# Delta-rule attention with a quantised feed-forward block: both batch rows in one inversion step, weights quantised inside the first turn, full blocks in the down product

### What does this kernel compute?

```python
def ref(x, W_qkvz, W_ba, conv_w, ..., W_out, w_gate, w_up, w_down):
    q, k, v, z = split(x @ W_qkvz)                  # 8 heads of 128 each
    q, k, v = silu(causal_depthwise_conv(q, k, v))  # 4 taps
    beta, g = sigmoid(b), -exp(A_log) * softplus(a + dt_bias)   # b, a = split(x @ W_ba)
    # gated delta rule, chunk by chunk, q and k normalised
    tri = tril((k * beta) @ k.T * decay, -1)
    Tm = inverse(eye + tri)
    v_n = Tm @ (v * beta) - (Tm @ (k * beta * exp(g))) @ S
    out = (q * exp(g)) @ S + (q @ k.T * decay) @ v_n
    S = S * exp(g_last) + (k * exp(g_last - g)).T @ v_n
    x = layernorm(x + (rmsnorm(out) * silu(z)) @ W_out)
    # fp4_linear quantises both operands in blocks of 16 and multiplies
    h = silu(fp4_linear(x, w_gate)) * fp4_linear(x, w_up)       # 256 -> 704
    return layernorm(x + fp4_linear(h, w_down))                 # 704 -> 256
```

### Which lines change?

The inversion takes the 16 matrices of both batch rows in one step per size, so that P and XX hold 128 products of 32x32 tiles, as the trace counts them, instead of 64 twice as often, and P32 stands once; XX, W and the inverse have room for both rows. X32, P64 and X64 stay one step for each row, some of them side by side. The feed-forward weights are loaded in ten pieces, quantised by VectorE and turned by TensorE (steps wl, wq, wt) among the steps of the first turn and of the stretch before it, and the large projection weights come in four parts inside the loop. The last block of the down product, 64 rows before, is padded to 128 with zeros. The products of gate and mask go straight into E, which the decay product reads, instead of a buffer gm with two halves; so they wait until the turn before has read E. In chains of small VectorE steps the wait moves from behind each step to ahead of the next. All lists of ORDER are new; TensorE's and SyncE's are shown.

```diff
 
 ORDER = {
     "PE": """
-        kt.0.0@4 vt.0.0@2 kk.0.1@3 kt.0.1@1 z.1.1@6 vt.0.1@3 xT+1@7 decay.3@0 ba+1@7 conv.0+1@2 P.0.2@3 conv.1+1@5
-        kq.0.0@1 conv.2+1@0 ks.0.0@7 qs.0.0@4 conv.3+1@6 XX.0.2@1 conv.4+1@3 P.0.4@4 conv.5+1@5 conv.6+1@2 xq.0-1@1
-        ks.0.1@6 XX.0.4@1 gate.0.0-1@4 P.0.8@1 sumsq.0.0+1@4 kq.0.1@7 XX.0.8@1 conv.7+1@0 P.0.16@1 sumsq.0.1+1@5
-        conv.8+1@6 gate.0.1-1@7 XX.0.16@4 conv.9+1@1 xq.1-1@5 up.0.0-1@3 P32.0@0 up.0.1-1@7 X32.0@5 conv.10+1@0
-        conv.11+1@3 P64.0@4 conv.12+1@2 kk.1.0@5 X64.0@6 conv.13+1@4 kk.1.1@1 y.0.0@7 qs.0.1@6 sumsq.1.0+1@3 ds.0.0@1
-        o.0.0@0 y.0.1@2 conv.14+1@6 o.0.1@5 vt.1.0@2 conv.15+1@1 kt.1.0@3 P.1.2@0 gate.1.0-1@7 XX.1.2@2 ds.0.1@5
-        conv.16+1@0 hq.0.0-1@4 conv.17+1@2 P.1.4@3 sumsq.1.1+1@6 vt.1.1@7 kq.1.0@1 sumsq.2.0+1@3 XX.1.4@4 gate.1.1-1@5
-        hT.0.0@4 P.1.8@1 conv.18+1@0 ks.1.0@4 up.1.0-1@6 hq.0.1-1@1 conv.19+1@2 XX.1.8@5 hT.0.1@3 conv.20+1@7 up.1.1-1@4
-        conv.21+1@5 qs.1.0@3 gsum+1@1 sumsq.2.1+1@4 conv.22+1@6 P.1.16@0 conv.23+1@1 XX.1.16@0 down.0-1@4 P32.1@5
-        qs.1.1@7 kq.1.1@0 X32.1@3 proj.0@2 decay.0+1@3 hq.1.0-1@7 sumsq.3.0+1@4 P64.1@0 hq.1.1-1@3 sumsq.3.1+1@2
-        decay.1+1@5 X64.1@7 ks.1.1@0 y.1.0@4 down.1-1@6 decay.2+1@7 y.1.1@3 o.1.0@1 o.1.1@6 ds.1.0@3 kt.1.1@4 z.0.0+1@1
-        z.0.1+1@2 z.1.0+1@6 hT.1.0@0 ds.1.1@1 hT.1.1@3 kk.0.0+1@5 proj.1@6""",
+        hq.1.0-2@5 wt.5@5 decay.2@2 hq.1.1-2@1 ds.1.0-1@0 z.0.0@1 down.1-2@3 kk.0.0@4 kk.0.1@3 hT.1.0-1@2 ds.1.1-1@5
+        hT.1.1-1@1 decay.3@0 wt.6@6 proj.1-1@7 kk.1.0@5 kk.1.1@2 kq.0.0@6 kt.0.0@5 z.0.1@0 xT+1@3 z.1.0@4 ba+1@1
+        conv.0+1@3 conv.1+1@4 wt.7@7 z.1.1@6 P.2@0 qs.0.0@6 conv.2+1@2 conv.3+1@1 conv.4+1@7 XX.2@3 conv.5+1@5 wt.8@6
+        vt.0.0@4 P.4@0 vt.0.1@1 conv.6+1@3 XX.4@0 qs.0.1@4 conv.7+1@2 P.8@0 kq.0.1@5 conv.8+1@1 wt.9@4 XX.8@6 conv.9+1@5
+        xq.0-1@0 P.16@4 gate.0.0-1@7 gsum+1@0 XX.16@4 wt.10@2 kt.0.1@3 wt.11@5 up.0.0-1@6 gate.0.1-1@5 wt.0+1@2 P32@0
+        xq.1-1@3 up.0.1-1@7 ks.0.0@6 X32.0@2 X32.1@4 sumsq.0.0+1@6 ks.0.1@1 vt.1.0@5 conv.10+1@0 P64.0@2 P64.1@4 X64.0@7
+        conv.11+1@2 y.0.0@3 y.0.1@7 ds.0.0@3 conv.12+1@7 wt.1+1@4 gate.1.0-1@1 conv.13+1@3 sumsq.0.1+1@0 o.0.0@4
+        conv.14+1@5 hq.0.0-1@0 hq.0.1-1@1 sumsq.1.0+1@6 conv.15+1@0 o.0.1@4 sumsq.1.1+1@2 ds.0.1@7 vt.1.1@1 up.1.0-1@4
+        wt.2+1@4 conv.16+1@3 kt.1.0@7 conv.17+1@6 conv.18+1@5 conv.19+1@4 sumsq.2.0+1@2 qs.1.0@7 X64.1@3 gate.1.1-1@6
+        wt.3+1@2 up.1.1-1@0 conv.20+1@7 sumsq.2.1+1@2 conv.21+1@6 kq.1.0@4 hT.0.0@5 kt.1.1@2 hT.0.1@0 ks.1.0@1
+        sumsq.3.0+1@4 decay.0+1@3 qs.1.1@5 ks.1.1@4 proj.0@1 sumsq.3.1+1@3 conv.22+1@6 kq.1.1@2 y.1.0@5 y.1.1@3
+        decay.1+1@5 conv.23+1@4 o.1.0@0 wt.4+1@0 o.1.1@7 down.0-1@3""",
...
     "SP": """
-        load+1 store-2""",
+        wl.2 wl.3 wl.4 wl.5 wl.6 wl.7 wl.8 store-2 wl.9 wl.0+1 load+2 wl.1+1""",
 }
...
+        def chunk(c):
+
+            rows, shape = (WP, [2, C]) if c < 8 else (P, [1, I])
+            cols = shape[0] * shape[1]
+            home = (hh[:, 0:I] if c % 2 == 0 else sg[:, :, :].rearrange("p a c -> p (a c)"))[0:rows, 0:cols]
+            return home, rows, cols
...
+
+            def wqkvz(i):
+                for k in range(CB):
+                    sp.dma_start(wq[:, k, :].rearrange("p (h d) -> p h d", d=HD)[:, :, i * D:(i + 1) * D],
+                                 W_qkvz[k * P:(k + 1) * P, :].rearrange("p (h d) -> p h d", d=HD)[:, :, i * D:(i + 1) * D]
+                                 ).then_inc(wqkvz_loaded[i], 16)
+
             for t, kind, at, _ in program(ORDER["SP"]):
                 par = t % 2
+                if kind == "load" and t == 1:
+                    for i in range(4):
+                        wqkvz(i)
+                    sp.dma_start(wo[:, :, :], W_out.rearrange("(h d) c -> d h c", d=D)).then_inc(wo_loaded, 16)
+                    sp.dma_start(nw[:, :], norm_weight.rearrange("(d o) -> d o", o=1)).then_inc(wo_loaded, 16)
...
+                elif kind == "wl":
+
+                    c, = at
+                    home, rows, cols = chunk(c)
+                    hold.wait_ge(filled["wt"].sem, max(c - 1, 0))
+                    if c < 8:
+                        src = (w_gate, w_up)[c // 4].rearrange("(i p) c -> p i c", p=WP)[:, 2 * (c % 4):2 * (c % 4) + 2, :]
+                        dst = home.rearrange("p (i c) -> p i c", i=2)
+                    else:
+                        src, dst = w_down[(c - 8) * P:(c - 7) * P, :], home
+                    sp.dma_start(dst, src).then_inc(w_loaded[c % 2], 16)
...
                     g, = at
                     hold.wait_ge(*gm_ready.at(t, g + 1))
                     for n in range(G):
-                        last = pe.matmul(ps[:, n * P:(n + 1) * P], gm[:, g % 2, n, :], upper, start=True, stop=True)
+                        last = pe.matmul(ps[:, n * P:(n + 1) * P], E[:, g * G + n, :], upper, start=True, stop=True)
...
                 elif kind == "P":
 
-                    if rest[0] == LEVELS[0]:
-                        hold.wait_ge(*first_X.at(t, b + 1))
+                    if at[0] == LEVELS[0]:
+                        hold.wait_ge(*first_X.at(t, 1))
                     else:
-                        hold.wait_ge(*empty(t, "XX", b, rest[0] // 2))
+                        hold.wait_ge(*empty(t, "XX", at[0] // 2))
+                    for u in range(U):
+                        for q in quads:
+                            last = pe.matmul(ps[q, wide(u)], MK[q, u, q], XX[q, 1, u, :], start=True, stop=True)
+                elif kind == "XX":
+
+                    if at[0] != LEVELS[0]:
+                        hold.wait_ge(*turned.at(t, LEVELS.index(at[0])))
+                    hold.wait_ge(*empty(t, "P", at[0]))
+                    for u in range(U):
+                        for q in quads:
+                            last = pe.matmul(ps[q, wide(u)], XX[q, 0, u, :], W[q, u, :], start=True, stop=True)
+                elif kind == "P32":
+
+                    hold.wait_ge(*empty(t, "XX", LEVELS[-1]))
+                    for u in range(U):
+                        for lo, hi in (quads[0:2], quads[2:4]):
+                            last = pe.matmul(ps[hi, wide(u)], MK[lo, u, hi], XX[lo, 1, u, :], start=True, stop=True)
+                elif kind == "X32":
...
                 elif kind == "hq":
                     hold.wait_ge(*quant.at(t, 10 * (b + 2)))
                     for i in range(3 * rest[0], 3 * rest[0] + 3):
-                        rows = P if i < IT - 1 else ILAST
-                        last = pe.transpose(ps[0:rows, (i % 3) * P:(i % 3 + 1) * P], hh[:, i * P:i * P + rows], ident)
+                        last = pe.transpose(ps[:, (i % 3) * P:(i % 3 + 1) * P], hh[:, i * P:(i + 1) * P], ident)
                 elif kind == "down":
+                    hold.wait_ge(*empty(0, "wt", 11))
                     hold.wait_ge(*empty(t, "hq", b, 1))
                     for i in range(IT):
-                        rows = P if i < IT - 1 else ILAST
-                        last = pe.matmul(ps[:, 0:C], hqT[0:rows, i, :], wd[0:rows, i, :], start=(i == 0), stop=(i == IT - 1))
+                        last = pe.matmul(ps[:, 0:C], hqT[:, i, :], wd[:, i, :], start=(i == 0), stop=(i == IT - 1))
                 last.then_inc(filled[kind].sem, 1)
+
+            def weight(n, ps):
+                c = n if n < 8 else 8 + (n - 8) // 2
+                home, rows, cols = chunk(c)
+                hold.wait_ge(w_step, 10 * (c + 1))
+                if n < 8:
+                    for i in range(2):
+                        for k in range(CB):
+                            to, at = (k * 2 + i) * WP, i * C + k * P
+                            last = pe.transpose(ps[:, to:to + WP], home[:, at:at + P], ident[0:WP, 0:WP])
+                else:
+                    for i in range(4) if n % 2 == 0 else range(4, IT):
+                        wide = P if i < IT - 1 else ILAST
+                        last = pe.transpose(ps[0:wide, i % 4 * P:(i % 4 + 1) * P], home[:, i * P:i * P + wide], ident)
+                last.then_inc(filled["wt"].sem, 1)
...
                     g, = at
                     hold.wait_ge(*gate_step.at(t, GATE_STEPS))
-                    hold.wait_ge(*filled["decay"].at(t, g - 1))
-                    pool.tensor_tensor(gm[:, g % 2, :, :], bc(strict, [P, G, P], 1), bc(gate[:, g * G:(g + 1) * G], [P, G, P]),
+                    for x in ("kk", "kq", "kt"):
+                        hold.wait_ge(*empty(t - 1, x, g // NG, g % NG))
+                    pool.tensor_tensor(E[:, g * G:(g + 1) * G, :], bc(strict, [P, G, P], 1), bc(gate[:, g * G:(g + 1) * G], [P, G, P]),
                                        ALU.mult).then_inc(gm_ready.sem, 1)
...
+            def weight(kind, at):
+                if kind == "wo":
+                    dve.wait_ge(wo_loaded, 32)
+                    dve.tensor_scalar(wo[:, :, :], wo[:, :, :], nw[:, 0:1], None, ALU.mult).then_inc(wo_ready, 1)
```

(177 more changed lines are left out.)

295 lines of the change are left out of this document (118 added, 177 removed).

### What does the profiler show before the change?

How to read it: one execution, slowest core, us unless ns; L and a number is a source line. 1 busy time by engine, 2 the same in 40 slices (tenths; PEclk the granted TensorE clock), 3 DMA queues, 4 the chain that set the end, 5 groups by cost and what they waited for, 6 DMA issues and landing times.

```text
span 3833.7 us, 136243 instructions
## 1 busy us (share of the span) xinstructions
PE 3683.7 (96%) x58148; PEld 3025.8 (79%) x58148; DVE 2718.9 (71%) x7473; ACT 2298.6 (60%) x7523; POOL 1085.2 (28%) x971
## 2 busy tenths in 40 slices
PE   2999999999999999999999999999999999999985
PEld 1788888888888888888888888888888888888874
DVE  5767777777767777767877667877767877767753
ACT  1666666666666666666666666666666666666641
POOL 0222322232322232322232322232322233322222
PEclk9999999999999999999999999999999999999997
DMA  2000000000000000000000000000000000000000
GB/s 87 2 5 8 7 2 8 8 8 8 8 2 8 8 8 8 8 3 8 8 8 8 8 7 4 8 8 8 8 8 3 8 8 8 8 8 3 8 5 6
DMA packets 25024, 33.26 MB, mean 9 GB/s; under 512 B 4963, under 2 KB 23779, under 8 KB 24163
## 3 DMA queue, kind: packets, MB, share of 16 engines
q1 hardware_dynamic: 24418, 24.54, 2.0%
HBM read 16.15 MB, written 8.39 MB: 6 GB/s over the span
## 4 chain that ended last, share of the span: by engine, by line
PE 83%; DVE 12%; issue 1%; POOL 1%; ACT 1%; DMA 0%; DVEq 0%; POOLq 0%; ACTq 0%
PE bank L522 15%; PE bank L668 9%; PE bank L654 6%; PE bank L567 5%; PE bank L627 5%; PE bank L679 5%; PE bank L551 4%; PE bank L592 4%; PE bank L584 3%; PE bank L529 3%; PE bank L645 3%; PE bank L639 3%; PE bank L633 3%; DVE qk L925 3%; PE bank L545 2%; PE bank L620 2%
## 5 line engine op out<-in xcount | busy, mean ns | idle before, releaser
L522 PE MATMUL bank<-xT,wq 128*128 128x262 f32 x3072 | 833.9, 398 | 12.6 <-DVE qk L925 9.9
L925 DVE SCALAR_TENSOR_TENSOR qk<-bank,cw,qk 128x256 f32<-128x256 f32 x1536 | 639.3, 474 | 49.0 <-ACT qk L700 45.4
L522 PEld LDWEIGHTS bank<-xT,wq 128*128 128x128 f32 x3072 | 536.1, 191 | 91.0 <-DVE qk L925 13.9
L344 POOL TENSOR_TENSOR qy<-qy,qm 128x704 f32<-128x704 f32 (+1 forms) x96 | 148.5, 1547 | 1610.3 <-DVE qm L342 1610.3
L925 DVE SCALAR_TENSOR_TENSOR vv<-bank,cw,vv 128x256 f32<-128x256 f32 x768 | 333.0, 477 | 205.1 <-ACT vv L700 201.4
L668 PE MATMUL bank<-wgu,xqT 128*128 128x352 f32 x1024 | 361.1, 476 | 1.2 <-DVE hh L1097 0.7
L1051 DVE SCALAR_TENSOR_TENSOR vt<-bank,eg,vt 128x128 f32<-128x128 f32 x512 | 143.5, 343 | 215.0 <-PE bank L627 215.0
L742 ACT ACTIVATE bank<-bank 128x128 f32<-128x128 f32 x1024 | 275.3, 270 | 32.4 <-PE bank L529 28.8
L700 ACT ACTIVATE vt<-bank,nk 128x128 f32<-128x128 f32 x512 | 146.2, 370 | 215.8 <-PE bank L575 215.8
L567 PE MATMUL bank<-qk 128*128 128x128 f32 x2048 | 272.4, 276 | 1.5 <-DVE ks L1032 1.5
L627 PE MATMUL bank<-S,qk 128*128 128x128 f32 x2048 | 272.3, 279 | 0.0
(11 more groups left out here) (164 smaller groups left out, 7802.6 us busy)
## 6 DMA issues: line engine op xcount, KB each, us to landing
xin<-in_L_attn_x_dram SPq DMA_DIRECT2D x32, 256.0 KB, 2.9
out_dram<-x SPq DMA_DIRECT2D x32, 256.0 KB, 3.2
wq<-in_L_attn_W_qkvz_dram SPq DMA_DIRECT2D x2, 2048.0 KB
wo<-in_L_attn_W_out_dram SPq DMA_DIRECT2D x1, 1024.0 KB
qk<-in_L_ffn_w_down_dram SPq DMA_DIRECT2D x1, 704.0 KB
qk<-in_L_ffn_w_gate_dram SPq DMA_DIRECT2D x1, 640.0 KB
qk<-in_L_ffn_w_up_dram SPq DMA_DIRECT2D x1, 640.0 KB
cst<-in_constants_dram SPq DMA_DIRECT2D x1, 272.0 KB
```

Source lines behind the costliest of these rows:

```text
L522: last = pe.matmul(ps[:, 0:NB * (HALO + P)], wq[:, k, col:col + D], xT[:, par, k, :, :], start=(k == 0), stop=(k == CB - 1))
L925: dve.scalar_tensor_tensor(out=a, in0=src[:, :, k:k + P], scalar=cw[:, j, k:k + 1], in1=a, op0=ALU.mult, op1=ALU.add).then_inc(conv_tapped ...
```

### How fast was the old version?

| what | value |
|---|---|
| time, median of 3 runs | 3832.14 us (3829.78 to 3836.74) |
| the profiled execution's own time | 3835.51 us |
| its span in the trace | 3833.7 us |
| TensorE products busy | 3683.7 us, 96% |
| TensorE weight loads busy (overlap the products) | 3025.8 us, 79% |
| VectorE busy | 2718.9 us, 71% |
| ScalarE busy | 2298.6 us, 60% |
| GpSimd busy | 1085.2 us, 28% |
| chain that ended last | 83% TensorE, 12% VectorE |
| first convolution product starts | 79.22 us |
| P of size 2 of batch row 1 starts, in two turns that follow each other | 2004.09 and 2118.52 us |

### Faster or slower?

Slower: a run takes 2.2% more time than it did.

The changed kernel takes 3917.34 us (median, 3908.98 to 3924.27), against 3833.79 before in the same comparison: 1.0218 of the time, 95% interval 1.0195 to 1.024. It is slower by about 84 us. The profiled execution has a span of 3916.5 us, 82.8 more than before.

A forecast was written before the change was run, and what follows sets the result against it. The prediction took TensorE to bound the kernel. From 3832 us it took off 77 and 17 (steady turns) and 54 (start), and added 10 (quantising) and 25 (waits): 3719 us, predicted as 3720, range 3675 to 3790.

The forecast's parts named there:

- what waits would come back: Inversion: wider round trips to VectorE and ScalarE and E freed later add 0.8 us a turn, 25 us.
- worst case: Inversion: eight double-size steps each make TensorE wait 0.6 us, 154 us in all, total about 3940; 0.07 for slower.
- What TensorE does less of: TensorE in steady turns: fewer shape changes save 77 us, full down-product blocks 17 us.
- 12 changes of shape a turn: Steady turns: 12 fewer visits to 32x32 tiles, about 0.20 us each, over 32 turns remove 77 us.
- two down products: Steady turns: full last blocks save 0.27 us, twice a turn over 32 turns, 17 us, if the odd block is the cause.
- The start: Before the first turn: first convolution at an estimated 25 us instead of 79.22, so 54 us less.
- quantising the weights inside the first turns: First turns: they have room for most of VectorE's 37 us of quantising; 10 us given back.
- The end: After the last turns: stays as it was, no gain or loss.

### Why was the prediction wrong?

The prediction said 3720 us, 3675 to 3790, with 0.90 for faster. The kernel took 3917 us, 2.2% slower than before.

**The main cause.** TensorE ran out of instructions. They reach it by DMA in packets of 256. Its idle time for which the profile shows no cause rose from 6.4 to 174.8 us, more than twice the loss of 83 us between the two profiled executions. Most stops stand 256 instructions apart, in the middle of groups of products; one follows another by no less than 3.29 us, and nine in ten of them end 2.2 to 2.8 us after a packet's start. A run, that is one P or XX of the inversion, is 128 products of 32x32 tiles, each with its weight load: 256 instructions that take 1.22 us. The changed order puts eight runs into 28 to 34 us, with one to four groups of other products between two. With half of each run left out, the idle time fell to 8.5 us and the time to 3667.5 us; with useless full-size work ahead of the runs, which added 161 us of busy time, the time rose by 39 us only. The kernel before had about the same number of instructions, but spread over the whole turn, and so seldom asked for a packet much sooner than one was there.

**The step that failed: what waits would come back.** The prediction's sum allowed 0.8 us of waits a turn, 25 us in all, for wider round trips to VectorE and ScalarE and for E being free later, and nothing for the supply of instructions. TensorE's idle time grew from about 0.6 to 6.7 us a turn in the middle, where a turn took 114.7 us before and 118.0 after. The round trips were not the reason: in the whole execution XX waited 2.6 us for the mask, P32 4.2 us for a copy and the first P 0.2 us for its operand, and the only wait put down to a step on E was 1.5 us, once, in the start. The largest wait for another engine that the new order brought to the turns was 14.8 us, for ScalarE's copy of x. The stops for instructions took 174.8 us, or 5.5 a turn. The prediction named them only as a part of its worst case, at 0.6 us for each of eight steps and 3940 us in all, with 0.07 for any slower end. That total was near the measured one in part by luck: it took the start's gain at 44 us, which came to 22, and counted no product time as saved, though some was. The trace of before held figures for a first price: idle time without a cause ahead of small products, up to 0.8 us, and packets that never start closer than 3.3 us. The eight runs and the 74 other products between them are 8.6 packets; at 3.3 us each that is 28 us at the least, and 32 at the 3.75 us that is the median between two stops. Measured, the stretch takes 28.1 to 33.8 us in the turns behind the first. In the turn that took 33.8 us, 9.0 were stops, and without them it would have been 25.

**The clock, which the prediction left out.** The granted clock fell to 1.2 GHz, the lower of its two levels, in 18 pieces of 82 us in all between the second turn and the last, 16 of them during or right behind a stop of 1.5 to 2.3 us; before there was none in these turns. By an estimate from 26 middle turns, in which products in such pieces took about 27 us longer, this cost about 1 us a turn. No run was made to part this from the stops.

**What TensorE does less of: borne out.** The prediction took off 12 changes of shape a turn (from full-size to small tiles and back) at 0.20 us and 0.27 us for each of two down products, 94 us in all or 2.9 a turn. The busy time in a middle turn fell from about 114.1 to 111.3 us, 2.8 a turn, although the lower clock added about 1. Over the whole execution, with the first turns and the end, it fell by 60.3 us. The twelve down products took 2.59 us instead of 2.88, 0.29 less against 0.27 forecast.

**The start: half right.** The prediction had the first convolution at an estimated 25 us and gave back 10 for quantising the weights inside the first turns, 44 us gained. It came at 16.50 us, 63 us sooner, but the first inversion only 22 us sooner. So 41 us were given back. From the first convolution to the first inversion TensorE's idle time ended by VectorE was 26 us, against 6 before; VectorE was busy 75 of the 93 us from 67 to 160. The first turns did not have the room. The granted clock was lower there as well, 0.80 from 67 to 160 us against 0.93 before; what that cost no run shows. The end was forecast unchanged and was 11 us shorter.

**The sum.** About 22 us gained at the start and 11 at the end, less 115 us lost over the 31 turns between, give the 83 us. Had the stops alone been away, the same account would have ended near 3740 us (3916.5 - 174.8); no run shows this, since work that fills the stops costs time or opens waits elsewhere. Moving two full-size products from just ahead of the inversion into it cut the idle time without a cause by 67 us and still ended 48 us slower, as ScalarE's copy of x and VectorE's steps were then waited for.

### What carries over to other kernels?

Count instructions, not only busy time, where small products are put together: here TensorE took a packet of 256 instructions (128 products with their loads) in no less than about 3.2 us in any run, mostly in about 3.75 where it starved, so a stretch with more than that many starves. Cutting each run in two, with the same instructions in the stretch, left 85.4 of the 174.8 us of stops and ended 44 us slower. Small products that are cheap when spread among full-size ones lose that when they are gathered, and the sign is idle time put down to "issue" in the middle of a run. Full-size products are what fills such a stretch, but first see what wait they cover where they stand.

### What had not been expected

- A stop falls on whatever product begins a packet: 1.27 us ahead of the last of eight full-size products, with no semaphore near.
- The packets themselves take about 1.1 us, but the shortest time between two starts is 3.28 us after and 3.31 before, so a packet's length is not the price of a block of instructions. After, no stop ended less than 2.17 us behind a packet's start, and no packet started less than 1.04 us behind a stop's end, which makes up most of that time.
- Eight more changes of shape a turn, with the runs cut in halves, added 91 us of busy time and took 89 us off the idle time put down to issue; the 44 us by which that kernel was slower are mostly new waits for VectorE and ScalarE, 38 us.
